# Attention sums added up and divided turn by turn during the attention, and Wo split in its drain

## What was changed

The fourth, unused rows of the values tile are set to one as well, so that each head leaves its denominator four times (rows 12 to 15), one beside each of its four numerator rows. In turn i the 16 rows of the four heads of turn i-1 are read back with four DMAs, one a head, so that a partition holds one of 4 heads x 4 rows x 8 stretches of 256 tokens, and the free dimension the three terms and the denominator. VectorE inverts the denominator (128x256) once a turn, GpSimd adds the terms and multiplies in three operations of 128x256 at steps 1 to 3 of the next turn, and the quotient (128 KB) goes to a new DRAM tensor `att_n`. The projection's stage reads finished quotients from it and only splits them; `spread` and its matmuls are gone. Wo is loaded in one piece and split by VectorE in the last steps of the attention, and the first parts (three chunks of the first two token groups) are loaded there too; the parts are multiplied in a new order, with the last chunk of those two groups behind. GpSimd's pieces are only the FFN's. Turns 0 and 1 are now written out ahead of the loop, and the last turn has 8 steps where it had 6.

```diff
+WOR_AT = 3 * 2048 + G * 2 * GW + G * S
+TC = 8
+TS = TOK // TC
...
+NTERM = NV + 1
+        att_n = nc.dram_tensor("att_n", (H, HD, TOK), F32).ap()
...
-        EXTRA = sbuf(late, "EXTRA", [P, 2, NV - 1, D], F32)
+        sbuf(late, "l_skip", [P, WOR_AT], F32)
+        WOR = sbuf(late, "WOR", [P, DC * D], F32)
+        sbuf(late, "l_skip2", [P, HH_AT - WOR_AT - DC * D], F32)
+        HNUM = sbuf(late, "HNUM", [P, 4, D], F32)
...
-        spread = b_xn[:, 1, :].rearrange("p (c n) -> p c n", c=DC)
+        terms = b_xn[:, :, :].rearrange("p a (b n) -> p (a b) n", n=TS)
...
-            nc.gpsimd.memset(VST[:, :, :, VR:VR + 1], 1.0).then_inc(m["vst_init"], 1)
+            nc.gpsimd.memset(VST[:, :, :, VR:OR], 1.0).then_inc(m["vst_init"], 1)
...
-        ctodo = [(wo[:, a:b], L0_AT + a, b - a, None) for a, b in wo_cols]
-        NWO = len(ctodo)
-        ctodo += [p for i in range(NI) for p in pieces(i)]
-        NUM = (XN[:, 0, :], XN[:, 1, :], SG[:, :])
-        DEN = (bias_half[:, :], gap[:, :], bias_half[:, :], gap[:, :])
-        o = dict((n, sem("o_" + n)) for n in ("zeros", "spread", "recip", "factor", "extra", "sum", "quotient"))
-        num_in = [sem(f"o_num_in{n}") for n in range(3)]
-        den_in = [sem(f"o_den_in{n}") for n in range(2)]
-        extra_in = [sem(f"o_extra_in{n}") for n in range(2)]
-
...
+        def ot(W, Z, g):
+            return Z[:, :, :] if g % 2 == 0 else half(W, 1).rearrange("p (c n) -> p c n", c=DC)
+        def load_num(eng, n):
+            g, c = PARTS[n]
+            if n >= NN:
+                eng.wait_ge(sc["low"], n - NN + 1)
+            eng.dma_start(NUM[n % NN], att_n[32 * c:32 * (c + 1), :, GW * g:GW * (g + 1)].rearrange(
+                "h d t -> (h d) t")).then_inc(num_in[n % NN], 16)
+        def output_high(act, n):
+            g, c = PARTS[n]
+            act.wait_ge(num_in[n % NN], 16 * (n // NN + 1))
             if g >= 2:
+                act.wait_ge(sc["products"], GT * (g - 1))
+            nc.scalar.copy(ot(WH, XTH, g)[:, c, :], NUM[n % NN]).then_inc(sc["high"], 1)
+        def output_low(dve, n):
+            g, c = PARTS[n]
+            dve.wait_ge(sc["high"], n + 1)
+            nc.vector.tensor_tensor(ot(WL, XTL, g)[:, c, :], NUM[n % NN], ot(WH, XTH, g)[:, c, :],
+                                    ALU.subtract).then_inc(sc["low"], 1)
+        def split_output_weight(dve, c):
+            if c == 0:
+                dve.wait_ge(o["wo_in"], 16)
+                dve.wait_ge(m["vst"], UNITS)
+            raw = WOR[:, D * c:D * (c + 1)]
+            wh, wl = (rows_of(half(W, 0), c) for W in (WH, WL))
+            nc.vector.tensor_copy(wh, raw).then_inc(o["wo_high"], 1)
+            dve.wait_ge(o["wo_high"], c + 1)
+            nc.vector.tensor_tensor(wl, raw, wh, ALU.subtract).then_inc(o["wo_low"], 1)
+        def settled_turn(i):
+            return not isinstance(i, int) or i >= 2
+        def load_terms(sp, i):
+            for x in sums_out:
+                sp.wait_ge(x, i * (TURN // G * 64))
+            sp.sem_inc(m["waited"], 1)
+            if isinstance(i, int) and i == 1:
+                sp.wait_ge(sb["transposed"], NT)
+            else:
+                sp.wait_ge(o["settled"], i * 16 - 16)
+            for h in range(4):
+                sp.dma_start(terms[32 * h:32 * (h + 1), :, :], att[bass.ds(i * 4 + (h - 4), 1)].rearrange(
+                    "h (e d) (c n) -> (h d c) e n", e=NTERM, c=TC)).then_inc(o["terms_in"], 16)
+        def store_quotient(sp, i):
+            sp.wait_ge(o["quotient"], i - 1)
+            sp.dma_start(att_n[bass.ds(i * 4 - 8, 4)].rearrange("h d (c n) -> (h d c) n", c=TC), terms[:, 0, :]
+                         ).then_inc(o["settled"], 16)
+        def invert_terms(dve, i):
+            dve.wait_ge(o["terms_in"], i * 64 - 64)
+            nc.vector.reciprocal(terms[:, NV, :], terms[:, NV, :]).then_inc(o["recip"], 1)
+        def add_terms(pool, i, n):
+            if n == 1:
+                pool.wait_ge(o["terms_in"], i * 64 - 64)
+            else:
+                pool.wait_ge(o["sum"], i - 1)
+            nc.gpsimd.tensor_tensor(terms[:, 0, :], terms[:, 0, :], terms[:, n, :],
+                                    ALU.add).then_inc(o["sum" if n == 1 else "total"], 1)
+        def divide_terms(pool, i):
+            pool.wait_ge(o["total"], i - 1)
+            pool.wait_ge(o["recip"], i - 1)
+            nc.gpsimd.tensor_tensor(terms[:, 0, :], terms[:, 0, :], terms[:, NV, :],
+                                    ALU.mult).then_inc(o["quotient"], 1)
+        def tail(i, k, at):
+            return isinstance(i, int) and i == TURNS and k == at
...
-            for k in range(TURN):
-                step(eng, 0, k)
-            with eng.Fori(1, TURNS - 1) as i:
+            for i in range(2):
                 for k in range(TURN):
                     step(eng, i, k)
-            for k in range(TURN):
-                step(eng, TURNS - 1, k)
-            for k in range(6):
-                step(eng, TURNS, k)
+            with eng.Fori(2, TURNS - 1) as i:
+                for k in range(TURN):
+                    step(eng, i, k)
+            for i in (TURNS - 1, TURNS):
+                for k in range(TURN):
+                    step(eng, i, k)
...
-            if is_last(i, k):
-                load_ahead(sp)
+            if tail(i, k, 0):
+                sp.wait_ge(m["q_ps"], UNITS)
+                sp.dma_start(WOR[:, :], wo).then_inc(o["wo_in"], 16)
+            if tail(i, k, 2):
+                sp.wait_ge(m["vst"], UNITS)
+                for n in range(2 * AHEAD):
+                    load_num(sp, n)
+            if k == 6 and settled_turn(i):
+                store_quotient(sp, i)
+            if k == 7 and (not isinstance(i, int) or 1 <= i < TURNS):
+                load_terms(sp, i)
...
+            if settled_turn(i):
+                if k in (1, 2):
+                    add_terms(pool, i, k)
+                elif k == 3:
+                    divide_terms(pool, i)
...
+            if tail(i, k, 4):
+                for n in range(AHEAD):
+                    output_high(act, n)
...
-            if is_last(i, k):
-                invert(dve, 0)
+            if k == 1 and settled_turn(i):
+                invert_terms(dve, i)
+            if tail(i, k, 2):
+                for c in range(DC):
+                    split_output_weight(dve, c)
+            if tail(i, k, 3):
+                for n in range(AHEAD):
+                    output_low(dve, n)
...
+        def part_bank(g, t):
+            return bank(t if g % 2 else 4 + t)
...
-                load_pieces(sp, sc, ctodo, craw_in, 1, 2, 1)
-                load_den(sp, 1)
-                sums_stored(sp, 2)
-                load_pieces(sp, sc, ctodo, craw_in, 2, None, 1)
+                load_terms(sp, TURNS)
+                load_pieces(sp, sc, ctodo, craw_in, 0, 2)
+                for g in range(G):
+                    sp.dma_start(X[:, GT * g:GT * (g + 1), :], x_mid[GT * g:GT * (g + 1)].rearrange("t p d -> p t d")
+                                 ).then_inc(cx_in[g], 16)
+                    if g == 0:
+                        store_quotient(sp, TURNS + 1)
+                        sp.wait_ge(o["settled"], 16 * TURNS)
+                        for n in range(2 * AHEAD, 2 * AHEAD + 4):
+                            load_num(sp, n)
+                for n in range(2 * AHEAD + 4, len(PARTS)):
+                    load_num(sp, n)
+                load_pieces(sp, sc, ctodo, craw_in, 2, None)
...
-                for n in range(2):
-                    add_extra(pool, n)
+                for n in (1, 2):
+                    add_terms(pool, TURNS + 1, n)
+                divide_terms(pool, TURNS + 1)
+                pool.wait_ge(o["wo_low"], DC)
                 for k, piece in enumerate(ctodo):
-                    if k == NWO:
-                        sums_stored(pool, 2)
-                    if NWO <= k < NWO + G * DC - 2:
-                        add_extra(pool, k - NWO + 2)
-                    if k == NWO + G * DC - 2:
+                    if k == 6:
                         inverse_root(pool, sc, 0)
-                    if k == NWO + 2 * L0_AT // CW:
+                    if k == 2 * L0_AT // CW:
                         pool.wait_ge(sc["products"], NT)
-                    split_piece(pool, sc, craw_in, k, piece, 1)
+                    split_piece(pool, sc, craw_in, k, piece)
...
+                def part(g, t, c):
+                    wh, wl = (rows_of(half(W, 0), c) for W in (WH, WL))
+                    return split_products(nc, part_bank(g, t), ot(WH, XTH, g)[:, c, P * t:P * (t + 1)],
+                                          ot(WL, XTL, g)[:, c, P * t:P * (t + 1)], wh, wl, c == 0, c == DC - 1)
+                pe.wait_ge(o["wo_low"], DC)
+                for n, (g, c) in enumerate(PARTS):
+                    if g == G - 1:
+                        break
+                    pe.wait_ge(sc["low"], n + 1)
+                    for t in range(GT):
```

(119 more changed lines are left out.)

## What the kernel has to compute

```python
x = x + 0.5 * L0_ffn(layernorm(x)); x = x + L0_attn(layernorm(x)); x = x + 0.5 * L0_ffn(layernorm(x))
x = x + 0.5 * L1_ffn(layernorm(x)); x = x + L1_attn(layernorm(x)); x = x + 0.5 * L1_ffn(layernorm(x))
# x is (8, 256, 512): 2048 tokens of 512. The change acts in L1_attn and ahead of the last L1_ffn.

def L1_attn(x, Wq_down, Wq_up, Wq_rope, Wkv_down, Wk_up, Wv_up, Wk_rope, Wo):   # 128 heads of 4, rope 64
    c_q, c_kv = x @ Wq_down, x @ Wkv_down
    q_c, k_c, v_c = (c_q @ Wq_up, c_kv @ Wk_up, c_kv @ Wv_up)        # each to (b, s, 128, 4)
    q_r, k_r = (x @ Wq_rope).reshape(b, s, 128, 64), x @ Wk_rope
    scores = (einsum('bqhd,bkhd->bhqk', q_c, k_c) + einsum('bqhd,bkd->bhqk', q_r, k_r)) / sqrt(68)
    out = einsum('bhqk,bkhd->bqhd', softmax(scores), v_c)
    return out.reshape(b, s, 512) @ Wo

def L1_ffn(x, w_gate_up, w_down):                                     # 512 -> 2 * 1376 -> 512
    gate_up = x @ w_gate_up.T
    return (silu(gate_up[..., :1376]) * gate_up[..., 1376:]) @ w_down.T
```

## Where the time went without the edit

| what | value |
|---|---|
| time before, median of 3 | 2825.31 us (2823.99 to 2827.84) |
| the profiled execution's own time | 2830.37 us |
| its span in the profile | 2828.6 us |
| TensorE (PE) busy | 2717.0 us, 96% |
| VectorE (DVE) busy | 1645.0 us, 58% |
| ScalarE (ACT) busy | 1620.7 us, 57% |
| GpSimd (POOL) busy | 1493.1 us, 53% |

### Its profile

One profiled execution on the slowest core, in us unless ns is written; L12 is line 12 of the kernel. 1 busy time (PEld: TensorE's weight loads), 2 busy tenths in 40 slices (PEclk: granted clock), 3 DMA queues, 4 the chain that ended last, 5 costly groups with the idle time before them and its releaser, 6 DMA issues. The chain is left out here.

```text
span 2828.6 us, 55020 instructions
## 1 busy us (share of the span) xinstructions
PE 2717.0 (96%) x16084; PEld 2125.8 (75%) x16084; DVE 1645.0 (58%) x2825; ACT 1620.7 (57%) x2000; POOL 1493.1 (53%) x1087
## 2 busy tenths in 40 slices
PE   7999999978999999999999999999999986799999
PEld 5878888856777777777777777777777763588887
DVE  7771222276777776777777777767777756522221
ACT  3331222165888888888888888888888870111221
POOL 2450000035777777777777777777777776500000
PEclk9999999989999999999999999999999987799999
DMA  3110000054333333333333333333333336400000
GB/s 130 56 56 19 15 15 15 1 211 130 75 79 77 75 76 78 77 75 77 79 78 74 78 77 79 73 79 77 78 74 79 77 89 224 127 0 15 15 15 16
DMA packets 117141, 200.79 MB, mean 71 GB/s; under 512 B 30561, under 2 KB 48993, under 8 KB 116706
## 3 DMA queue, kind: packets, MB, share of 16 engines
q1 hardware_dynamic: 108786, 184.67, 25.1%
q10 hardware_dynamic: 8304, 15.47, 1.7%
HBM read 89.92 MB, written 41.94 MB: 47 GB/s over the span
## 5 line engine op out<-in xcount | busy, mean ns | idle before, releaser
L1144 POOL TENSOR_TENSOR PL<-PB,PH 128x1024 f16<-128x1024 f32 x512 | 1087.1, 2144 | 404.2 <-ACT PH L1241 401.2
L1265 DVE TENSOR_REDUCE MXS<-psum 128x2 f32<-128x512 f32 x1024 | 654.6, 679 | 2.7 <-PE psum L1168 2.7
L1241 ACT CAST PH<-PB 128x1024 f16<-128x1024 f32 x512 | 535.9, 1047 | 44.5 <-ACT PB L1238 0.4
L1238 ACT ACTIVATE PB<-psum 128x1024 f32<-128x1024 f32 x512 | 523.1, 1022 | 7.7 <-PE psum L1228 0.9
L50 PE MATMUL psum<-XAH,WRH 128*128 128x512 f32 x1024 | 405.4, 396 | 1.7 <-DVE VREST L766 1.4
L1228 PE MATMUL psum<-X,K 128*128 128x512 f32 x1024 | 407.1, 398 | 0.0
L1227 PE MATMUL psum<-X,K 89*128 89x512 f32 x1024 | 406.2, 397 | 0.0
L51 PE MATMUL psum<-XAH,WRL 128*128 128x512 f32 x1024 | 405.9, 396 | 0.0
L52 PE MATMUL psum<-XAL,WRH 128*128 128x512 f32 x1024 | 403.6, 394 | 0.0
L1168 PE MATMUL psum<-K,X 72*128 72x256 f32 x2048 | 374.5, 305 | 3.8 <-ACT X L1251 3.6
L483 ACT ACTIVATE SG<-psum 128x512 f32<-128x512 f32 x88 | 52.6, 598 | 515.4 <-PE psum L52 515.4
(11 more groups left out here) (141 smaller groups left out, 4273.6 us busy)
## 6 DMA issues: line engine op xcount, KB each, us to landing
X<-X SPq DMA_DIRECT2D x256, 256.0 KB, 2.9
RAW<-in_ffw SPq DMA_DIRECT2D x44, 384.0 KB, 3.1
WRAW<-in_wrope SPq DMA_DIRECT2D x64, 256.0 KB, 3.2
att<-OSB SPq DMA_DIRECT2D x512, 32.0 KB, 1.6
exq<-X SPq DMA_DIRECT2D x16, 512.0 KB, 4.1
exk<-X SPq DMA_DIRECT2D x16, 512.0 KB, 3.8
K<-exk SPq DMA_DIRECT2D x256, 32.0 KB
X<-exq SPq DMA_DIRECT2D x512, 8.0 KB
```

What stands on the lines that cost most here:

```text
L1144: nc.gpsimd.tensor_tensor(PL[:, k % 2, half_at], PB[:, b, :], PH[:, k % 2, half_at], ALU.subtract).then_inc(m["p_low"], 1)
L1238: nc.scalar.activation(PB[:, b, :], ST[b], ACT.Exp, scale=SC).then_inc(m["exps"], 1)
L1241: nc.scalar.copy(PH[:, slot, 1024 * b:1024 * (b + 1)], PB[:, b, :]).then_inc(m["p_high"], 1)
L1265: nc.vector.tensor_reduce(MXS[:, (k - 1) % 2, 2 * j:2 * j + 2], MX[j % 2].rearrange("p (q n) -> p q n", q=2), AXX, ALU.max).then_inc(m["ma ...
```

## Expected

TensorE was taken to bound the kernel in the attention but not in the projection stage behind it. From 2825 us, 62 us gained there and 6 us lost in the attention gave 2769 us, range 2748 to 2798 us.

## On the chip

Change in run time: -0.44%.

The changed kernel takes 2813.68 us (median of 6 runs, 2812.0 to 2815.72), the kernel before 2825.82 us (median of 6, 2823.99 to 2827.84): a ratio of 0.9956, 95% interval 0.9944 to 0.9969. It is faster by 12 us, or 0.4%, where 56 us were forecast, and outside the range of 2748 to 2798 us. The profiled span is 2811.2 us, with a mean granted clock of 0.988.

A forecast was written before the change was run, and what follows sets the result against it.

The forecast's parts named there:

- The gain behind the attention: Projection stage after the attention: finished quotients end TensorE's waiting, so the stage ends at 2398 us, not 2460, gaining 62 us.
- the attention's end 10 us later: Drain of the attention: its end moves back about 10 us, since VectorE splits Wo and three parts there.
- 43 us for the 192 projection products: Projection stage: TensorE's 192 products take 43 us at the later pace of 177 in 40 us.
- 10 us for a low clock and VectorE: Projection stage: some 10 us for a clock starting low and VectorE's 16 subtractions and 16 residual additions.
- 15 us of layernorm: Behind the projection products: 15 us of layernorm before the stage's end at 2398 us.
- The cost in the attention: Attention turns: the inversion just fits but delays maxima now and then, 0.2 us a turn on TensorE, 6 us in 31.
- VectorE's room: Attention, one step a turn: a 1.67 us inversion just fits VectorE's 1.86 us of idle time a step.
- The rival that GpSimd's three operations would cost something: Attention: GpSimd's three operations might hold part of the 1.73 us a turn; forecast to fit, 0.6 against 1.5 us idle.
- The way to the other side: Attention: inversion or 640 KB a turn holds TensorE up over 2 us a turn; 2.3 us gives 2834 us; slower 0.04.

## Review

### Why the prediction was wrong: the drain's gain was right, the attention's cost was forecast eight times too small

The main cause of the outcome: the change saves 64 us behind the attention and gives back 50 us inside it, 1.73 us in each turn, because four more DMA issues fall in the step in which SyncE's queue was already full, and because a 1.74 us inversion on VectorE stands ahead of work that TensorE (PE) needs. With the reads issued one step earlier in the turn and the inversion cut to 8 of 256 columns, which takes both delays out of the attention and leaves the rest of the change in but for most of the division, the kernel took 2763.1 us against 2827.5 us of the kernel before (ratio 0.9766, interval 0.975 to 0.9782); the change as it stands has 0.9956 (0.9944 to 0.9969).

**The gain behind the attention: right in size, and in its largest term.** The prediction put it at 62 us: the attention's end 10 us later, then 43 us for the 192 projection products, 10 us for a low clock and VectorE, and 15 us of layernorm. Measured it is 64.5 us in the trace and 64.4 us in the kernel without the two delays. The products and what they need took 51.7 us (2382.3 to 2434.0) where they had taken 111.8 (2337.9 to 2449.6), against 53 forecast. The granted clock, 0.56 in the 10 us ahead of them, was 0.79 on average in the first 20 us, 0.91 in the next 20 and 0.99 then. One pause is left: from 2409 us PE waits 3.5 us for a residual addition, which stands on VectorE behind the subtraction of a late part. That part's read of 256 KB took 12.3 us on the chain that ended last; it was issued behind three reads of 1 MB of the residual tiles, but no run shows that these are why.

The other terms were off by more, and that their sum fits so well is in part luck. The last product with the values ends 21.0 us after the last minus-maximum where it ended 16.7 us after it, 4 us later and not 10, although VectorE's split of Wo holds PE up for 8.2 us there. Of layernorm and transposes 5.2 us are left in the open where they took 7.0 before, not 15. Against these some 16 us too many stand 7 and 4 us too few: the sum starts at 2320 us, but before the change the last product with the values ended at 2327.1, and the 3.8 us between that product and the projection had no term. And it ends at 2460 us, where the last FFN began at 2456.6, which took another 3 us off the gain.

**The cost in the attention: the failed step.** The prediction put it at 0.2 us in each of 31 turns, 6 us. It is 1.73 us a turn (53.41 in place of 51.68), 50.5 us from the first unit to the last. A turn has eight steps, and in each a new unit of two heads and 512 tokens enters. The cost has two parts.

- *The reads' issue time on SyncE's queue had no term in the sum.* The prediction spoke of the DMAs only as 640 KB that might hold TensorE up. The price is elsewhere: in the attention one queue, SyncE's, issues all DMAs in order, and in step 7 of a turn its issues, with the short gaps between them, already filled 6.24 of 6.45 us before the change. The four reads and the wait ahead of them put 2.2 us in, the next step's first DMA went out 2.6 us late, and with it the unit's extra rows (`exq`), which the matmuls of its maxima read and for which PE waited 0.77 us a turn. With the reads at step 6, where there are no stores of sums (and the store of the quotient at step 4), this wait was gone, a turn took 1.04 us less and the kernel was 29 us faster (2785.9 us), with all of the work still in it. With the reads cut to an eighth of their bytes and left in step 7, the wait stayed and the time was 2813.9 us: here the bytes cost nothing and the issues did. The Trainium skill bears on this in "DMA: Bandwidth & Descriptors", section "Rules for kernel authors": issuing from several engines brings no bandwidth, it only saves the sequencer's issue time. The traces agree that this issue time is what ran out here; that another engine's queue would help was not run.

- *VectorE's room was taken as an average.* The prediction set the inversion, 1.67 us by its estimate and 1.74 us in the trace, against 1.86 us of idle time a step, from two waits of a step added up. Those are two gaps of about 0.9 us at two places, one for PE's product with the values and one for ScalarE's copy, and an operation at the end of step 1 can use neither before the minus-maximum and the first maxima of step 2, which come out up to 1.7 us late; PE then waits for the minus-maximum (0.31 us a turn) and for the maxima's banks (0.46 us a turn). With 8 columns inverted in place of 256 both waits went, a turn took 0.67 us less and the kernel was 21 us faster (2794.5 us).

The two add up: 29 and 21 us one by one, 52 us together. The rival that GpSimd's three operations would cost something fell: they are 0.74 us each, in steps where GpSimd had a gap of 2.0 us, and a turn with all three of them in it took 51.68 us, as before the change.

**The way to the other side** that the prediction named, the inversion or the data holding TensorE up by over 2 us a turn, was near: 1.73 us was reached, with the queue's issue time in the place of the data.

### What to carry to other kernels

In a loop in which one engine never rests, look at each in-order queue before calling anything free, the DMA queue of SyncE among them: add up its issue times step by step, and put new DMAs in the step where it idles. Idle time of an engine counts only in the gap where the new operation will stand and ahead of what that engine must deliver next; a sum over several gaps is no room for one long operation. What is saved once behind a loop is soon given back inside it: 1.73 us a turn took 50 of 64 us here, and moving the four reads by one step alone won back 29 of them.

### What the runs showed of the hardware

The time to issue a DMA did not depend on its bytes: 327 ns in the median for the reads of 128 KB each and for those of 16 KB, with the same number of runs of memory. With the waits and register steps between, four of them held the queue for about 2 us.

Casts and subtractions of VectorE between SBUF tiles took a multiple of their time beside GpSimd's subtraction. In the drain, the last steps of the attention, the first and the last of four equal casts of Wo's quarters, with GpSimd's subtraction beside the first:

```profile
2364.20 4.43 POOL L1181 TENSOR_TENSOR PL<-PB,PH 128x1024 f16<-128x1024 f32 x2
...
2364.62 2.02 DVE L1030 CAST WH<-WOR 128x512 fp32r<-128x512 f32 x1
...
2374.52 0.90 POOL L1071 TENSOR_TENSOR b_xn<-b_xn 128x256 f32<-128x256 f32 x1
...
2375.89 0.41 DVE L1030 CAST WH<-WOR 128x512 fp32r<-128x512 f32 x1
```

The cast takes 2.02 us beside the subtraction and 0.41 us alone, and the subtraction that follows 2.51 and 0.69 us. "GPSIMD Engine Reference", section "Specifications", of the Trainium skill says that GpSimd shares its SBUF interfaces with VectorE, with contention for some of VectorE's instructions; this trace agrees, by those four lengths. The whole split of Wo in the drain took 12.5 us (6.8 us for the low halves and 5.7 for the high ones); four pairs at the lengths alone would be 4.4 us.
